# Linear stage: results in two shared banks, state applied in 64-row halves, one residual for both sequences

### What does this kernel compute?

```python
h = h + _L0_attn_ref(_layernorm(h, axis=-1), W_q, W_k, W_v, W_out)

def _L0_attn_ref(x, W_q, W_k, W_v, W_out):
    H, dh, dv = (8, 16, 64)
    Q = _elu_feature_map((x @ W_q.T).reshape(B, T, H, dh)).transpose(0, 2, 1, 3)
    K = _elu_feature_map((x @ W_k.T).reshape(B, T, H, dh)).transpose(0, 2, 1, 3)
    V = (x @ W_v.T).reshape(B, T, H, dv).transpose(0, 2, 1, 3)
    KV = jnp.einsum('bhti,bhtj->bhtij', K, V)
    S = jnp.cumsum(KV, axis=2)
    z = jnp.cumsum(K, axis=2)
    num = jnp.einsum('bhti,bhtij->bhtj', Q, S)
    den = jnp.maximum(jnp.einsum('bhti,bhti->bht', Q, z), 1e-06)[..., None]
    out = (num / den).transpose(0, 2, 1, 3).reshape(B, T, H * dv)
    return out @ W_out.T
```

### Which lines change?

- The results of a tile go to banks 0 and 1, heads 0 to 3 in one and 4 to 7 in the other, for both sequences in turn. So the outputs of a sequence wait until ACT has copied those of the other (`la_lo`).
- The state is applied by halves of 64 rows: rows 0 to 63 into bank 0, rows 64 to 127 into bank 1. `lsbd` of one sequence and tile is 128x256 in place of 128x512, masked by `hquad` (four columns) in place of `hmask` (eight), and is double-buffered.
- Both sequences' states lie in bank 2, and are updated one after the other between the two sequences' outputs.
- Both projections go to bank 3, and one residual instruction adds them. In the very last tile they go to bank 1.
- The text denominators use bank 3 in place of bank 1. The feature transposes of the next stage are split, one sequence before and one after the last outputs.

```diff
@@ -228,7 +228,7 @@
         lo = sb2("lo", [P, 2, 4, P])
-        lsbd = sb2("lsbd", [P, 2, LH * LV])
+        lsbd = sb2("lsbd", [P, 2, 2, 4 * LV])
         xl = sb2("xl", [P, 2 * TILES, D])
@@ -248,6 +248,11 @@
         BANK_DEN = (BANK_LQ, BANK_LK)
+        BANK_LOUT = 3
+
+        def last(p, i):
+            return p == PAIRS - 1 and i == TT
+
         TILE_ORDER = [3, 4, 2, 1, 0]
@@ -894,8 +899,9 @@
 
-            BO, BS, BA = 0, 2, 4
+            BO, BS, BY, BA = 0, 2, 3, 4
             PAIR_ROWS = P // 4
+            HALF_ROWS = P // 2
 
@@ -915,41 +921,50 @@
                 r = ROWS[i]
-                bank = BO + s
                 if i == 0 and s == 0:
                     pe.wait_ge(S["la_vdone"], nth(p, 2 * TILES, 2 * TT + 1))
-                if i == 0 and s == 1:
-                    pe.wait_ge(S["la_q"], nth(p, 3, 3))
+                if 2 * i + s >= 1:
+                    pe.wait_ge(S["la_lo"], nth(p, 2 * TILES, 2 * i + s))
                 if i >= 1:
                     pe.wait_ge(S["la_sbd"], nth(p, 2 * TT, 2 * (i - 1) + s + 1))
-                    pe.wait_ge(S["seq_tile"], nth(p, 2 * TILES, 2 * (i - 1) + s + 1))
-                    for g in range(4):
-                        pe.matmul(ps[:, bank, g * r:(g + 1) * r], lsbd[:, s, g * P:(g + 1) * P], lq[:, s, i * P:i * P + r],
-                                  start=(g == 0), stop=False, skip_group_check=True)
+                    for q in range(2):
+                        for a in range(2):
+                            rows_ = slice(a * HALF_ROWS, (a + 1) * HALF_ROWS)
+                            pe.matmul(ps[:, BO + a, q * P:q * P + r], lsbd[rows_, (i - 1) % 2, s, q * P:(q + 1) * P],
+                                      lq[rows_, s, i * P:i * P + r], start=(q == 0), stop=False, skip_group_check=True)
                 pe.wait_ge(S["la_masked"], nth(p, 2 * TILES, 2 * i + s + 1))
                 for h in range(LH):
-                    p0, g = LV * (h % 2), h // 2
-                    mm = pe.matmul(ps[p0:p0 + LV, bank, g * r:(g + 1) * r], lv[0:r, s, i, h * LV:(h + 1) * LV],
-                                   la[0:r, s, h, 0:r], start=(i == 0 and h < 2), stop=True, skip_group_check=True)
+                    p0, q, a = LV * (h % 2), h // 2 % 2, h // 4
+                    mm = pe.matmul(ps[p0:p0 + LV, BO + a, q * P:q * P + r], lv[0:r, s, i, h * LV:(h + 1) * LV],
+                                   la[0:r, s, h, 0:r], start=(i == 0 and q == 0), stop=True, skip_group_check=True)
                 mm.then_inc(S["la_ot"], 1)
 
-            def la_state(p, s, i):
-                if i == 0 and s == 0:
+            def la_states(p, i):
+                if i == 0:
                     pe.wait_ge(S["la_vdone"], nth(p, 2 * TILES, 2 * TILES))
-                if i >= 1:
-                    pe.wait_ge(S["la_sbd"], nth(p, 2 * TT, 2 * (i - 1) + s + 1))
-                for g in range(4):
-                    rows_ = slice(g * PAIR_ROWS, (g + 1) * PAIR_ROWS)
-                    mm = pe.matmul(ps[rows_, BS + s, 0:2 * LV], lktok[:, s, i, rows_], lv[:, s, i, 2 * g * LV:2 * (g + 1) * LV],
-                                   start=(i == 0), stop=(i == TT - 1), skip_group_check=True)
+                else:
+                    pe.wait_ge(S["la_sbd"], nth(p, 2 * TT, 2 * i))
+                for s in range(2):
+                    for g in range(4):
+                        rows_ = slice(g * PAIR_ROWS, (g + 1) * PAIR_ROWS)
+                        mm = pe.matmul(ps[rows_, BS, s * 2 * LV:(s + 1) * 2 * LV], lktok[:, s, i, rows_],
+                                       lv[:, s, i, 2 * g * LV:2 * (g + 1) * LV],
+                                       start=(i == 0 and s == 0), stop=(i == TT - 1), skip_group_check=True)
                 mm.then_inc(S["la_state"], 1)
 
-            def la_project(p, s, i):
+            def la_project(p, i):
                 r = ROWS[i]
-                pe.wait_ge(S["la_lo"], nth(p, 2 * TILES, 2 * i + s + 1))
-                for g in range(4):
-                    mm = pe.matmul(ps[0:r, BO + s, 0:D], lo[:, s, g, 0:r], w_loT[:, g, :],
-                                   start=(g == 0), stop=(g == 3))
+                if i == 0:
+                    pe.wait_ge(S["la_q"], nth(p, 3, 3))
+                else:
+                    pe.wait_ge(S["seq_tile"], nth(p, TILES, i))
+                if last(p, i):
+                    pe.wait_ge(S["la_lo"], nth(p, 2 * TILES, 2 * TILES))
+                for s in range(2):
+                    pe.wait_ge(S["la_lo"], nth(p, 2 * TILES, 2 * i + s + 1))
+                    for g in range(4):
+                        mm = pe.matmul(ps[0:r, BO + 1 if last(p, i) else BY, s * D:(s + 1) * D], lo[:, s, g, 0:r], w_loT[:, g, :],
+                                       start=(g == 0), stop=(g == 3))
                 mm.then_inc(S["la_y"], 1)
@@ -1000,7 +1015,7 @@
                     for s in range(2):
-                        mm = pe.matmul(ps[0:TXT, BANK_LTXT, s * LH:(s + 1) * LH], lqz[:, s, TOK:T], hmask[:, :], start=True, stop=True)
+                        mm = pe.matmul(ps[0:TXT, BY, s * LH:(s + 1) * LH], lqz[:, s, TOK:T], hmask[:, :], start=True, stop=True)
                     mm.then_inc(S["la_den"], 1)
@@ -1016,7 +1031,7 @@
                     for s in range(2):
-                        mm = spread(ps[:, BANK_LTXT, (1 + s) * P:(1 + s) * P + TXT], s, TT)
+                        mm = spread(ps[:, BY, (1 + s) * P:(1 + s) * P + TXT], s, TT)
                     mm.then_inc(S["la_rT"], 1)
@@ -1054,19 +1069,20 @@
                     else:
-                        for s in range(2):
-                            la_project(p, s, i - 1)
+                        la_project(p, i - 1)
                     la_scores(p, 1, i)
-                    for s in range(2):
-                        la_outputs(p, s, i)
-                        if i < TT:
-                            la_state(p, s, i)
-                        if i == 0 and s == 0:
-                            spread_text()
-                if p == PAIRS - 1:
-                    turn_features(0, BANKS_FIRST)
-                for s in range(2):
-                    la_project(p, s, TT)
+                    la_outputs(p, 0, i)
+                    if i < TT:
+                        la_states(p, i)
+                    if i == 0:
+                        spread_text()
+                    if i == TT and p == PAIRS - 1:
+                        pe.wait_ge(S["la_masked"], nth(p, 2 * TILES, 2 * TILES))
+                        turn_features(0, BANKS_FIRST, [0])
+                    la_outputs(p, 1, i)
+                    if i == TT and p == PAIRS - 1:
+                        turn_features(0, BANKS_FIRST, [1])
+                la_project(p, TT)
 
@@ -1525,16 +1541,18 @@
             def la_keep_state(p, s, i):
-                dve.wait_ge(S["la_state"], nth(p, 2 * TT, 2 * i + s + 1))
-                dve.tensor_tensor(lsbd[:, s, :].rearrange("p (g h v) -> p g h v", g=4, h=2),
-                                  ps[:, 2 + s, 0:2 * LV].rearrange("p (h v) -> p h v", h=2).unsqueeze(1).broadcast_to([P, 4, 2, LV]),
-                                  hmask[:, :].rearrange("p (g h) -> p g h", g=4).unsqueeze(3).broadcast_to([P, 4, 2, LV]), ALU.mult).then_inc(S["la_sbd"], 1)
-
-            def la_residual(p, s, i):
+                if s == 0:
+                    dve.wait_ge(S["la_state"], nth(p, TT, i + 1))
+                state = ps[:, 2, s * 2 * LV:(s + 1) * 2 * LV].rearrange("p (h v) -> p h v", h=2)
+                dve.tensor_tensor(lsbd[:, i % 2, s, :].rearrange("p (q h v) -> p q h v", q=2, h=2),
+                                  state.unsqueeze(1).broadcast_to([P, 2, 2, LV]),
+                                  hquad[:, :].rearrange("p (q h) -> p q h", q=2).unsqueeze(3).broadcast_to([P, 2, 2, LV]), ALU.mult).then_inc(S["la_sbd"], 1)
+
+            def la_residual(p, i):
                 r = ROWS[i]
-                dve.wait_ge(S["la_y"], nth(p, 2 * TILES, 2 * i + s + 1))
-                at_ = seq[0:r, bass.ds((2 * p + s) * TILES + i, 1), :]
-                dve.tensor_tensor(at_, ps[0:r, s, 0:D].unsqueeze(1), at_, ALU.add).then_inc(S["seq_tile"], 1)
+                dve.wait_ge(S["la_y"], nth(p, TILES, i + 1))
+                at_ = seq[0:r, 2 * p * TILES + i:(2 * p + 1) * TILES + i + 1:TILES, :]
+                dve.tensor_tensor(at_, ps[0:r, 1 if last(p, i) else BANK_LOUT, 0:2 * D].rearrange("p (s d) -> p s d", s=2), at_, ALU.add).then_inc(S["seq_tile"], 1)
 
@@ -1608,8 +1626,7 @@
                     if i >= 1:
-                        for s in range(2):
-                            la_residual(p, s, i - 1)
+                        la_residual(p, i - 1)
                     la_mask(p, 1, i)
@@ -1624,8 +1641,7 @@
                     scale_features(0, BANKS_FIRST)
-                for s in range(2):
-                    la_residual(p, s, TT)
+                la_residual(p, TT)
                 dve.drain().then_inc(S["lin_free"], 2)
@@ -1965,7 +1981,8 @@
```

(11 more changed lines are left out.)

### Where does the old version spend its time?

One profiled execution on the slowest core, in us unless ns is written; L12 is line 12 of the kernel. 1 busy time (PEld: TensorE's weight loads), 2 busy tenths in 40 slices (PEclk: granted clock), 3 DMA queues, 4 the chain that ended last, 5 costly groups with the idle time before them and its releaser, 6 DMA issues.

```text
span 700.6 us, 13245 instructions
## 1 busy us (share of the span) xinstructions
PE 659.2 (94%) x4445; PEld 504.8 (72%) x4445; DVE 487.5 (70%) x1172; ACT 401.9 (57%) x835; POOL 130.6 (19%) x199
## 2 busy tenths in 40 slices
PE   4999999999999998899999989899999999999996
PEld 2687678768767884676677555456888888888896
DVE  4666576576657659656756777775787787778886
ACT  2465555655555565114313556478877768767684
POOL 5102300220220032313320952802000000000000
PEclk8999989999999999999999989999999999999999
DMA  4100200020035000000000000000342112111110
GB/s 122 49 2 5 75 11 4 15 71 0 4 105 131 2 1 0 2 2 1 1 2 10 2 1 1 1 1 1 68 118 60 46 54 66 45 59 28 28 33 10
DMA packets 25452, 21.71 MB, mean 31 GB/s; under 512 B 3750, under 2 KB 19500, under 8 KB 25407
## 3 DMA queue, kind: packets, MB, share of 16 engines
q1 hardware_dynamic: 24751, 20.81, 10.5%
q10 hardware_dynamic: 528, 0.15, 0.1%
q0 software_dynamic: 128, 0.16, 0.1%
HBM read 19.67 MB, written 1.28 MB: 30 GB/s over the span
## 4 chain that ended last, share of the span: by engine, by line
PE 77%; DVE 9%; issue 6%; DVEq 2%; POOL 2%; ACT 2%; POOLq 1%; ACTq 0%
PE ps L1207 15%; PE ps L1222 14%; PE ps L659 8%; PE ps L708 6%; PE ps L763 3%; PE ps L951 3%; PE ps L932 3%; PE ps L927 2%; PE ps L1092 2%; PE ps L1125 2%; PE ps L911 2%; PE ps L689 2%; PE ps L792 1%; PE ps L677 1%; PE ps L799 1%
## 5 line engine op out<-in xcount | busy, mean ns | idle before, releaser
L2041 ACT ACTIVATE hid<-ps,vcol_f 128x512 f32<-128x512 f32 (+1 forms) x160 | 107.0, 673 | 47.1 <-PE ps L1207 46.8
L1763 DVE TENSOR_TENSOR hid_l<-hid,hid_h 128x512 fp32r<-128x512 f32 (+1 forms) x160 | 103.0, 648 | 32.7 <-ACT hid_h L2043 29.4
L2043 ACT ACTIVATE hid_h<-ps,vcol_f 128x512 fp32r<-128x512 f32 (+1 forms) x120 | 80.4, 670 | 0.0
L1825 ACT ACTIVATE prob<-ps,nmax 128x512 f32<-128x512 f32 x64 | 44.0, 687 | 52.8 <-DVE nmax L1284 50.8
L708 PE MATMUL ps<-v_tok,probT 128*128 128x128 f32 x512 | 69.7, 280 | 0.7 <-DVE seq L1299 0.4
L708 PEld LDWEIGHTS ps<-v_tok,probT 128*128 128x128 f32 x512 | 64.0, 196 | 3.0 <-issue 3.0
L1207 PE MATMUL ps<-y_h,w_h 128*128 (+2 forms) x160 | 60.9, 380 | 0.1
L1207 PE MATMUL ps<-y_l,w_h 128*128 (+2 forms) x160 | 60.8, 380 | 0.0
L1207 PE MATMUL ps<-y_h,w_l 128*128 (+2 forms) x160 | 60.7, 379 | 0.0
L1222 PE MATMUL ps<-hid_h,w_l 128*128 128x512 f32 (+1 forms) x160 | 59.7, 373 | 0.0
L1222 PE MATMUL ps<-hid_h,w_h 128*128 128x512 f32 (+1 forms) x160 | 59.6, 372 | 0.0
(11 more groups left out here) (289 smaller groups left out, 1371.4 us busy)
## 6 DMA issues: line engine op xcount, KB each, us to landing
gate_b<-gimg_d SPq DMA_DIRECT2D x31, 256.0 KB, 3.2
w<-in_L_txt_W SPq DMA_DIRECT2D x8, 256.0 KB, 2.8
w_raw<-in_L_ffn_W SPq DMA_DIRECT2D x8, 256.0 KB, 3.8
w_e<-in_L_ffn_W SPq DMA_DIRECT2D x8, 256.0 KB, 4.5
gate_b<-gtxt_d SPq DMA_DIRECT2D x8, 154.0 KB, 2.9
x_in<-in_x SPq DMA_DIRECT2D x4, 256.0 KB, 3.8
out<-seq SPq DMA_DIRECT2D x4, 256.0 KB
w_k<-in_L_txt_Wk SPq DMA_DIRECT2D x4, 64.0 KB, 1.8
```

Of the source, the lines that this page charges most:

```text
L1763: dve.tensor_tensor(hid_l[:, e % 2, f, 0:width], hid[:, n % 4, 0:width], hid_h[:, e % 2, f, 0:width].bitcast(F32), ALU.subtract).then_inc( ...
L1825: act.activation(prob[:, n % 2, :], ps[:, n % 2, :], ACT.Exp, bias=nmax[:, n:n + 1], accum_out=psum_e[:, n:n + 1]).then_inc(S["prob_ready" ...
L2041: op = act.activation(hid[:, n % 4, 0:width], ps[:, n % 4, 0:width], ACT.Gelu_apprx_tanh, bias=bias)
L2043: op = act.activation(hid_h[:, e % 2, f, 0:width], ps[:, n % 4, 0:width], ACT.Gelu_apprx_tanh, bias=bias)
```

### How long did it take before?

| | us |
|---|---|
| median of 3 runs | 703.04 |
| all runs | 703.04, 708.7, 702.41 |
| profiled execution, its own time | 702.37 |
| its span in the trace | 700.6 |
| PE busy | 659.2 (94%) |
| DVE busy | 487.5 (70%) |
| ACT busy | 401.9 (57%) |
| POOL busy | 130.6 (19%) |
| TensorE clock granted, share of full | 0.98 |

### What did the forecast say?

The prediction took the linear stage to be bound by TensorE. Its terms, 5.1 + 0.8 - 0.5 - 0.6 - 0.1 = 4.7 us saved, led from 703.04 to 698.3 us, range 694.8 to 701.8.

### What happened to the run time?

The kernel now needs 1.0% less time.

| | before | after |
|---|---|---|
| median of 20 runs, us | 705.46 | 697.37 |
| ratio of after to before | | 0.990 (95%: 0.9878 to 0.9922) |
| profiled execution: span, us | 700.6 | 698.8 |
| PE busy, us | 659.2 | 657.7 |
| DVE busy, us | 487.5 | 482.1 |

The kernel became 1.0% faster, 7.0 us with an interval of 5.5 to 8.6. That is more than the 4.7 us forecast, and the time is inside the predicted range. The medians of all 20 runs lie 8.1 us apart; the ratio, its interval and the 7.0 us compare the fast executions of both kernels alone, without those that took over 1.5% more than the kernel's fastest.

What follows compares the result with a forecast made beforehand.

Steps and rivals of the forecast that it cites:

- the state application: Linear stage, 16 applications on TensorE: 64-row halves take 0.69 to 0.86 us instead of 1.09, saving likeliest 0.32 each, 5.1 us.
- The other terms: Linear stage besides state applications: tile 0 saves 0.8 us; shared banks cost 0.5, last tile 0.6, double-width residual 0.1.
- The 0.86: Upper time of a state application, us, from four alternating 64-row attention scores, 474.29 to 474.72, 108 ns each.
- 32-row scores at 86 ns: Scores twice as wide, 0.69/8 = 86 ns each; gave the lower time of a state application, 0.69 us.
- The wait for the shared banks: Sequence 1's outputs wait for ACT's eviction, about 0.72 us against 0.70 of states between: 0.5 us lost over 6 tiles.
- Tile 0: Sequence 1's outputs no longer wait for the text queries' division: 0.41 us per pair, 0.8 us saved.
- The last tile: No states there: pair 0's wait for ACT is bare, about 0.6 us lost; in pair 1 feature transposes fill it.
- The residual of double width: End of a pair: one residual of double width ends it some 0.1 us later.
- The shorter copies: Shorter state copies on DVE are off the path, as DVE has slack; they gain nothing.
- The slower end: Linear stage: applications stay at 1.09 us, 10 tiles each pay 0.72: 709.4 us; slower by over 1% had chance 0.03.

### Why the forecast held, and which term was too small

The forecast was a gain of 4.7 us, to 698.3 us, most likely within 1%. Measured were 697.37 us and a gain of 7.0 us (ratio 0.990, 0.9878 to 0.9922), which lies on the border of that 1%.

That the two times are only 0.9 us apart is partly luck. The forecast counted from 703.04 us, the median of three runs of the kernel before; over 20 runs it was 705.46. The gain itself was larger than forecast by a half, and most of that is one term: the state application was forecast to save 5.1 us and saved 7.02. The other terms were forecast at 0.4 us lost in all and came out at some 0.2 us gained.

Below, a pair's loop is the stretch of the trace from the second group of scores in tile 0 to the end of the pair's last projection. Before the change it took 37.19 us for the first pair and 38.11 for the second, after it 33.69 (in a second profile) and 34.27, all at full clock.

**Main cause.** The state is applied to a tile by four matmuls on 64 rows of the array in place of 128, and those of the upper and lower rows run side by side. This takes 0.65 to 0.72 us in place of 1.09, twelve times, and 0.60 to 0.67 in place of 1.05 in the four tiles with 77 text columns. With the 128-row form alone put back into the changed kernel, the two pairs' loops lost 3.53 and 3.49 us, 7.02 in all, and the kernel ran as before the change (ratio 1.0001, 0.9953 to 1.0049).

**Why it is faster.** It is neither the smaller amount of work nor a cheaper load. With all four matmuls on the lower 64 rows, same count and shapes, an application of 128 columns took 1.08 to 1.16 us, as with full rows, and the second pair's loop was 3.52 us longer. It is the use of both halves at once. The Trainium skill says this of row tiles (TensorE: Matmul & The Clock Gate, "Why this matters for your kernels"): a lone matmul of 32 rows lasts as long as one of 128, and the gain is that several run together. For 64 rows these runs agree: 1.08 us for one half against 1.09 for the full array. The order in which the kernel issues the halves didn't matter: with both lower matmuls first and both upper ones after them, the application took the same 0.65 and 0.72 us. There too the instructions start two at a time, 0.01 us apart. How those of different halves come together is not shown by these runs.

**The saving of the state application was under-sized.** This is the term that was off. The forecast gave an application 0.69 to 0.86 us, likeliest 0.77. The 0.86 came from scores of the softmax attention that also alternate between the two halves of 64 rows: a group of four instructions in 0.43 us, so 108 ns each. The application took 0.65 to 0.72 us, or 81 to 90 ns for each of its eight. The saving was thus 7.02 us against 5.1.

The step that failed was to scale that group of four by its count. A group has a part that is paid once. In the trace of the kernel before, the eight full-row instructions of an application start 0.11 us apart, except that about 0.21 us pass from the first to the second and again from the last to the next group. So the group takes 0.11 us for each and some 0.21 once: 8 x 0.11 + 0.21 = 1.09. Side by side, two instructions start within 0.01 us of each other, and such a pair takes the place of one. The group of four is two pairs, 2 x 0.11 + 0.21 = 0.43, and the new application is four pairs, 4 x 0.11 + 0.21 = 0.65, as measured. So two times of the kernel before, 1.09 us for eight in a row and 0.43 for two pairs, held the right answer; doubling 0.43 counted the 0.21 twice. The other row that the forecast used, 32-row scores at 86 ns, came nearer, but with other rows and widths.

**The wait for the shared banks** was forecast at 0.5 us for six tiles, as ACT's copy with its hand-overs (taken as 0.72 us) exceeds the two state updates (0.70) a little. The net cost was smaller: with full rows put back, the three image tiles 1 to 3 took 0.05 us more than before the change in the second pair (24.78 against 24.73) and 0.07 more in the first. The wait is 0.67 to 0.68 us and the updates in it take 0.57, which leaves 0.10 bare, near the 0.05 to 0.1 forecast; the application behind it also takes 0.72 in place of 0.65, so 0.17 us a tile. What the forecast lacked is that the updates of both sequences, run as one group, take 0.57 us in place of 0.35 and 0.36, which gives 0.14 back. That they hide most of the wait was right: moved behind both outputs, they made the second pair's loop 2.43 us longer.

**Tile 0** was forecast at 0.41 us per pair, for the text queries' division that no longer stands in TensorE's way. Put back alone, this wait showed a gap of 0.46 us and cost 0.53 us in the second pair. In the trace the second pair's tile 0 became 0.61 us shorter, from second scores to next first scores (4.16 to 3.55 us). That is 0.39 of gap, 0.07 of outputs that no longer follow a gap (1.02 us in place of 1.09), and the 0.14 of the grouped state updates.

**The last tile.** In the first pair, forecast at 0.6 us lost, the wait for ACT's copy is bare and TensorE stood 0.53 us; with full rows put back this tile was 0.60 us longer than before the change. In the second pair the feature transposes fill the wait, as forecast, but not for nothing: with full rows put back this tile was 0.20 us longer than before, as the split transposes take 0.66 and 0.65 us in place of 1.17 and the last projections 1.86 in place of 1.75. The residual of double width, forecast at 0.1 us, took 0.42 us in place of 0.29 behind the first pair.

**Off the path.** DVE lost 5.4 us of busy time, from shorter state copies and half as many residuals. The shorter copies brought nothing, as forecast: with the wide ones put back together with the full rows, the matmuls explain the whole loss of the second pair's loop (six of 0.44, one of 0.45 and one of 0.39 us make 3.48 of its 3.49).

**The slower end** (709.4 us) needed no overlap of the halves and the full wait of 0.72 us in every tile; neither came about.

### What carries over to other kernels?

Where a stationary block holds zeros because only some rows belong to some columns, split it by rows into halves that write different banks: the matmuls of the two halves ran side by side here, and 16 groups of four matmuls gave back 7 us of 705. The banks that this takes can be won by letting two streams share them in turn, if other TensorE work as long as the eviction (here 0.57 us of updates against a wait of 0.67) is placed between the two users; left bare, this wait cost 2.43 us in one pair. Price a short group of matmuls as a fixed part and a part for each step, fitted to two groups of different length, and not by the mean of one group. Read such a small gain from a stretch of the trace between two fixed marks, at full clock, and not from spans that vary by more than the gain.

### What did the runs show of the hardware?

Half the rows on one half of the array cost as much as all rows (1.08 and 1.09 us for the same count of instructions), and two halves together 0.65 us, whatever the order of issue. Within a group the starts, or with both halves the starts of two at once, lie 0.11 us apart, with about 0.21 us at the first step and behind the last (traces of the kernel before, of the changed one and of the one with the lower half alone). The Trainium skill (TensorEngine Tiling (Array Packing), "Gotcha 1: PSUM Pressure") says that different row tiles can't access the same PSUM bank at a time; both halves in one bank was not tried, so no run here shows it.

The granted clock was at its lower level, 1.2 GHz, at the start of the first pair's tile loop in some profiles and not in others. In the profiled run of the changed kernel it was 0.52 of full there, after a stretch in which PE was busy for 6.77 of 9.70 us (windows; us; PE, load, DVE, ACT and POOL busy; clock, DMA share, GB/s):

```profile
278.00:287.70 9.70, 6.77 (x45) 4.07 (x43) 8.32 (x22) 3.23 (x10) 4.66 (x7) 1.00 0.01 2
287.70:290.80 3.10, 3.06 (x26) 2.11 (x26) 1.76 (x3) 0.00 (x0) 1.47 (x3) 0.52 0.00 0
```

How busy TensorE was in that stretch doesn't tell the profiles apart: in the profile of the kernel before it was busy for the same 6.77 of 9.70 us, and the clock stayed at 1.00. What decides is not shown. The loop of the changed kernel took 35.25 us, and 33.69 in the profile of the same kernel with the clock at full: 1.56 us, nearly half of what the change gives in that pair.
